# A two-layer decoder: BF16 pieces in the binary feed-forward, a new order in the dense cross-attention, prefetches moved

**Profile.** The page is one execution under the profiler, slowest core; times in us unless marked ns, Lnnn a source line. Parts: engine busy times, 40 slices in busy tenths (PEclk is TensorE's granted clock), DMA queues, the critical chain, the costliest instruction groups (busy, mean ns, idle before and its releaser), DMA issues. The chain is left out here.

```text
span 1914.0 us, 48607 instructions
## 1 busy us (share of the span) xinstructions
PE 1702.0 (89%) x16548; PEld 1277.1 (67%) x16548; DVE 1310.3 (68%) x4860; ACT 1000.8 (52%) x3354; POOL 762.4 (40%) x1377
## 2 busy tenths in 40 slices
PE   6999999999768899885998889569999999999698
PEld 5566666666445566554998677457777777776687
DVE  5799999999245555544887677357777777777322
ACT  3566666666223444344333455267676767674343
POOL 2344344344311111101111565166777777776122
PEclk9999999999879999997999999879999999999899
DMA  9533424323342222211100000356666666663200
GB/s 273 181 103 109 139 97 140 113 99 120 112 133 71 74 65 66 68 26 31 12 2 2 1 2 2 93 125 160 167 168 171 170 167 169 170 167 75 96 18 18
DMA packets 215931, 190.20 MB, mean 99 GB/s; under 512 B 148500, under 2 KB 190308, under 8 KB 215684
## 3 DMA queue, kind: packets, MB, share of 16 engines
q1 hardware_dynamic: 192964, 136.08, 25.9%
q10 hardware_dynamic: 22720, 51.00, 9.1%
HBM read 94.42 MB, written 76.28 MB: 89 GB/s over the span
## 5 line engine op out<-in xcount | busy, mean ns | idle before, releaser
L2507 POOL TENSOR_SCALAR l1xa_probs<-l1xa_probs,l1xa_inverse,l1xa_gain 112x282 f32<-112x282 f32 (+2 forms) x768 | 345.6, 471 | 167.9 <-DVE l1xa_inverse L2434 167.7
L1598 DVE TENSOR_REDUCE l0xa_less_old<-l0xa_ps_r 112x2 f32<-112x750 f32 x128 | 114.3, 935 | 117.9 <-PE l0xa_ps_r L1418 117.9
L2361 ACT ACTIVATE l1xa_probs<-l1xa_ps_s,l1xa_neg_max 112x282 f32<-112x282 f32 (+1 forms) x512 | 191.7, 385 | 0.0
L1142 POOL TENSOR_TENSOR l0sa_probs<-l0sa_kept,l0sa_exps 128x448 f32<-128x448 f32 x64 | 65.0, 1016 | 262.5 <-issue 190.8
L1086 DVE MATCH_REPLACE8 l0sa_left<-l0sa_top,l0sa_left 128x112 f32<-128x112 f32 x672 | 166.9, 258 | 0.7 <-issue 0.5
L2441 DVE COPY l1xa_probsT<-l1xa_ps_r 128x448 f32<-128x448 f32 x256 | 143.5, 616 | 23.6 <-PE l1xa_ps_r L2246 21.8
L2361 ACT ACTIVATE l1xa_probs<-l1xa_text,l1xa_neg_max 112x77 f32<-112x77 f32 x256 | 93.2, 364 | 118.2 <-DVE l1xa_neg_max L2426 118.2
L2246 PE MATMUL l1xa_ps_r<-all_ident,l1xa_probs 112*96 112x112 f32 (+2 forms) x1024 | 133.6, 276 | 19.4 <-DVE l1xa_probsT L2441 7.7
L896 PE MATMUL l0sa_ps_r<-l0sa_audio,ctxp_w_k_audio 128*128 128x282 f32 x512 | 138.4, 410 | 4.3 <-ACT l0sa_values L1038 4.1
L1084 DVE MAX8 l0sa_top<-l0sa_left 128x8 f32<-128x112 f32 x672 | 136.1, 261 | 0.4
L904 PE MATMUL l0sa_ps_r<-ctxp_w_v_audio,l0sa_audio 128*126 128x512 f32 (+1 forms) x288 | 135.7, 599 | 0.4
(11 more groups left out here) (270 smaller groups left out, 3996.1 us busy)
## 6 DMA issues: line engine op xcount, KB each, us to landing
scratch_k<-l0sa_keys SPq DMA_DIRECT2D x32, 750.0 KB, 4.1
l1xa_kT<-scratch_k ACTq DMA_DIRECT2D x64, 375.0 KB, 4.5
scratch_v_audio<-l0sa_values SPq DMA_DIRECT2D x32, 504.0 KB
scratch_rel<-l1xa_rel SPq DMA_DIRECT2D x32, 444.5 KB, 6.6
l1xa_v<-scratch_v_audio ACTq DMA_DIRECT2D x32, 384.0 KB
l1xa_skew<-scratch_rel SPq DMA_DIRECT2D x32, 269.5 KB, 3.5
scratch_spread<-l1xa_probs SPq DMA_DIRECT2D x64, 134.8 KB, 5.5
l0xa_context<-in_ctxT SPq DMA_DIRECT2D x16, 375.0 KB, 3.7
```

The source lines that it names most:

```text
L1598: nc.vector.tensor_reduce(less_old[:, b % 2, first:first + NQ + 1:NQ], banks(("query", n, half))[:S, :, 0:CTX], AX_X, ALU.max, negate=True ...
L2361: last = nc.scalar.activation(probs[:, n % PROBS, h, to:end], sources[j], ACT.Exp, bias=neg_max[:, n % 2, j, h:h + 1], accum_out=total[:, ...
L2507: last = nc.gpsimd.tensor_scalar(at, at, inverse[:, n % 2, j, h:h + 1], gain[:, j:j + 1], ALU.mult, ALU.mult)
```

**Starting point.**

| | us |
| --- | --- |
| median of 3 runs | 1918.6 |
| the profiled execution | 1915.82 |
| its span | 1914.0 |
| PE busy | 1702.0 (89%) |
| DVE busy | 1310.3 (68%) |
| ACT busy | 1000.8 (52%) |
| POOL busy | 762.4 (40%) |
| mean granted TensorE clock | 0.964 |

**Reference program.**

```python
def _L0_xattn_ref(q, k, v, W_q, W_k, W_v, W_o):      # 16 heads of 16, context of 375 rows
    Q = apply_rope(heads(q @ W_q.T)); K = apply_rope(heads(k @ W_k.T)); V = heads(v @ W_v.T)
    attn = softmax(einsum('bhqd,bhkd->bhqk', Q, K) / 4)
    return merge(einsum('bhqk,bhkd->bhqd', attn, V)) @ W_o.T

def _L1_ffn_ref(x, w1, b1, w2, b2):                  # 256 -> 1024 -> 256
    def _binarize(w):
        return mean(abs(w), axis=1, keepdims=True) * sign(w)
    h = gelu(einsum('bsd,hd->bsh', x, _binarize(w1)) + b1, approximate=False)
    return einsum('bsh,dh->bsd', h, _binarize(w2)) + b2

x = _layernorm(x + _L0_attn_ref(x, ...))             # top-32 self-attention
x = _layernorm(x + _L0_xattn_ref(x, ctx, ctx, ...))  # dense cross-attention
x = _layernorm(x + _L0_ffn_ref(x, ...))              # quantised feed-forward
x = _layernorm(x + _L1_attn_ref(x, ...))             # causal self-attention
x = _layernorm(x + _L1_xattn_ref(x, ctx, ...))       # relative cross-attention, 3 streams
x = _layernorm(x + _L1_ffn_ref(x, ...))              # binary feed-forward
```

**Change tried.** In the binary feed-forward both operands become BF16: the signs are written as BF16, and x and the hidden values are each cut into three BF16 pieces (first piece, remainder, second piece, remainder), whose products are summed in the same PSUM bank. The first product runs two batches ahead, the second has two banks. Its weights are loaded during the relative cross-attention, one load in four slots of that stage's second half. In the dense cross-attention projections and transposes move to other slots, ScalarE's wait for the constants moves from its start to its first use of them, and the prefetch for later stages goes out one load in two slots instead of all at slot 2. In the first stage one group of context loads is issued ahead of the loads of x.

```diff
@@ sparse_attention, loads @@
+            load_group(1)
             for i in range(1, B // X_GROUP):
...
-                if i == 1:
-                    load_group(1)
@@ cross_attention_rope, SyncE @@
-                if n == 2:
-                    for to, source in prefetch:
-                        sp.dma_start(to, source).then_inc(prefetched, 16)
+                if n >= NQ and n % 2 == 1 and n // 2 - NQ // 2 < len(prefetch):
+                    to, source = prefetch[n // 2 - NQ // 2]
+                    sp.dma_start(to, source).then_inc(prefetched, 16)
@@ cross_attention_rope, TensorE (the other engines follow this order) @@
                 if is_quad(n + LEAD):
                     scores_by_query(n + LEAD)
-                if i == 1 and is_batch(b - 1):
+                if i == 0 and is_batch(b + 3):
+                    project_q(b + 3)
+                if i == 1 and is_batch(b - 2):
+                    project_out(b - 2)
+                if i == 2 and is_batch(b - 1):
                     turn_back(b - 1)
-                if i == 2 and is_batch(b - 1):
-                    turn_output(b - 1)
                 if i == 2 and is_batch(b + 3):
                     project_k(b + 3)
-                    project_xT(b + 3)
-                if i == 3 and is_batch(b + 3):
-                    project_q(b + 3)
+                if i == 3 and is_batch(b - 1):
+                    turn_output(b - 1)
+                if i == 3 and is_batch(b + 4):
+                    project_xT(b + 4)
                 if i == 3 and is_batch(b + 1):
                     project_v(b + 1)
                 if is_quad(n):
                     scores_by_key(n)
-                if i == 3 and is_batch(b - 1):
-                    project_out(b - 1)
@@ cross_attention_rope, ScalarE @@
                 if b >= 2:
                     act.wait_ge(av_done, NQ * (b - 1))
+                else:
+                    act.wait_ge(ones_ready, 2)
...
-            act.wait_ge(ones_ready, 2)
@@ cross_attention_relative, SyncE @@
+                if n >= QUADS // 2 and n % 4 == 0 and (n - QUADS // 2) // 4 < len(prefetch):
+                    to, source = prefetch[(n - QUADS // 2) // 4]
+                    sp.dma_start(to, source).then_inc(prefetched, 16)
@@ ffn_binary, TensorE @@
                     for c in range(EC):
+                        for k in range(PARTS):
+                            last = nc.tensor.matmul(ps_h[m // HALF][:, m % HALF * S:(m % HALF + 1) * S],
+                                                    sign1[:, c, m * P:(m + 1) * P], x_parts[:, b % 2, k, c * S:(c + 1) * S],
...
+                    for k in range(PARTS):
+                        last = nc.tensor.matmul(ps_y[b % 2][:S, 0:E], parts[:, b % KEEP, k, m, :], sign2[:, m, :],
...
+            for b in range(B):
+                if is_batch(b + 3):
+                    turn_x(b + 3)
+                if is_batch(b + 2):
+                    up(b + 2)
                 down(b)
@@ ffn_binary, ScalarE: first piece of the hidden values, behind their four activations @@
+                nc.scalar.copy(flat(parts[:, b % KEEP, 0, half, :]), flat(hidden[:, b % 2, half, :])).then_inc(first, 1)
@@ ffn_binary, VectorE @@
+            def rest_of_hidden(b, i):
+                half = slice(HALF * i, HALF * i + HALF)
+                dve.wait_ge(first, 2 * b + i + 1)
+                wait(dve, third, 2 * (b - 1) + i + 1)
+                nc.vector.tensor_tensor(rest[:, i], flat(hidden[:, b % 2, half, :]), flat(parts[:, b % KEEP, 0, half, :]),
+                                        ALU.subtract).then_inc(less, 1)
+
+            def third_of_hidden(b, i):
+                half = slice(HALF * i, HALF * i + HALF)
+                dve.wait_ge(second, 2 * b + i + 1)
+                nc.vector.tensor_tensor(flat(parts[:, b % KEEP, 2, half, :]), rest[:, i],
+                                        flat(parts[:, b % KEEP, 1, half, :]), ALU.subtract).then_inc(third, 1)
...
+            for b in range(B):
+                if is_batch(b + 3):
+                    rest_of_x(b + 3)
+                if is_batch(b - 2):
+                    norm.apply(nc, dve, b - 2)
+                if is_batch(b + 3):
+                    third_of_x(b + 3)
+                if is_batch(b - 1):
+                    add_residual(b - 1)
+                if is_batch(b + 2):
+                    rest_of_hidden(b + 2, 0)
+                    rest_of_hidden(b + 2, 1)
+                    third_of_hidden(b + 2, 0)
+                    third_of_hidden(b + 2, 1)
@@ ffn_binary, GpSimd @@
+                if is_batch(b + 3):
+                    second_of_x(b + 3)
+                if is_batch(b - 1):
+                    norm.gpsimd(nc, pool, b - 1, passed_pool)
+                    add_bias(b)
+                if is_batch(b + 2):
+                    second_of_hidden(b + 2, 0)
+                    second_of_hidden(b + 2, 1)
```

More of the change, by code:

```diff
@@ L1357, in _ @@
                     swap_k(b + 3)
+                if i == 0 and is_batch(b + 3):
+                    swap_q(b + 3)
                 if i == 3 and is_batch(b + 1):
                     place_max(b + 1)
-                if i == 3 and is_batch(b + 3):
-                    swap_q(b + 3)
             sp.wait_ge(prefetched, 16 * len(prefetch))
@@ L2038, in cross_attention_relative_weights, with cross_attention_relative @@
     return w, loads
-def cross_attention_relative(nc, shared, name, weights, store):
+def cross_attention_relative(nc, shared, name, weights, store, prefetch):
     NQ = 4
@@ L2186, in _ @@
                     fetch_band(n - 1)
+                if n >= QUADS // 2 and n % 4 == 0 and (n - QUADS // 2) // 4 < len(prefetch):
+                    to, source = prefetch[(n - QUADS // 2) // 4]
+                    sp.dma_start(to, source).then_inc(prefetched, 16)
+            sp.wait_ge(prefetched, 16 * len(prefetch))
         @block.tensor
@@ L2528, in _, with ffn_binary_weights, ffn_binary @@
             norm.gpsimd(nc, pool, B - 1, passed_pool)
-def ffn_binary(nc, shared, name, a, out):
+def ffn_binary_weights(buf, a):
+    w = {"w1": buf.sb("w1", [P, EC, HID]), "bias1": buf.sb("bias1", [P, FC]), "w1_rows": buf.sb("w1_rows", [P, FC, E]),
+         "w2": buf.sb("w2", [P, FC, E]), "w2_rows": buf.sb("w2_rows", [P, EC, HID]), "bias2": buf.sb("bias2", [S, E])}
+    loads = [(w["w1"][:], a["L1_ffn_w1T"].rearrange("(c p) n -> p c n", p=P)),
+             (w["bias1"][:], a["L1_ffn_b1"]),
+             (w["w1_rows"][:], a["L1_ffn_w1"].rearrange("(c p) n -> p c n", p=P)),
+             (w["w2"][:], a["L1_ffn_w2T"].rearrange("(c p) n -> p c n", p=P)),
+             (w["w2_rows"][:], a["L1_ffn_w2"].rearrange("(c p) n -> p c n", p=P)),
+             (w["bias2"][:], a["L1_ffn_b2"].rearrange("(a n) -> a n", a=1).partition_broadcast(S))]
+    return w, loads
+def ffn_binary(nc, shared, name, weights, out):
     x, ident = shared["x"], shared["ident"]
     HALF = FC // 2
+    PARTS, KEEP = 3, 3
     with ExitStack() as ctx:
         buf = Buffers(nc, ctx, name, shared["semaphores"])
-        w1, w2 = buf.sb("w1", [P, EC, HID]), buf.sb("w2", [P, FC, E])
-        w1_rows, w2_rows = buf.sb("w1_rows", [P, FC, E]), buf.sb("w2_rows", [P, EC, HID])
+        w1, w2, w1_rows, w2_rows, bias1, bias2 = (
+            weights[n] for n in ("w1", "w2", "w1_rows", "w2_rows", "bias1", "bias2"))
+        sign1, sign2 = buf.sb("sign1", [P, EC, HID], BF16), buf.sb("sign2", [P, FC, E], BF16)
         negative = buf.sb("negative", [P, EC * HID])
@@ L2560, in ffn_binary, with is_batch, flat @@
             "prep", "signs_ready", "diag_ready", "row_raw", "row_ready"))
-        xs_ready, xT_raw, xT_ready, h_raw, gelu_done = (buf.sem(n) for n in (
-            "xs_ready", "xT_raw", "xT_ready", "h_raw", "gelu_done"))
+        xT_raw, x_first, x_less, x_second, x_third = (buf.sem(n) for n in (
+            "xT_raw", "x_first", "x_less", "x_second", "x_third"))
+        h_raw, gelu_done, first, less, second, third = (buf.sem(n) for n in (
+            "h_raw", "gelu_done", "first", "less", "second", "third"))
         y_raw, scaled, x_bias_ready, z_ready = (buf.sem(n) for n in ("y_raw", "scaled", "x_bias_ready", "z_ready"))
[L2566 to L2572, removed]
+        def is_batch(b):
+            return 0 <= b < B
+        def flat(piece):
+            return piece.rearrange("p m s -> p (m s)")
         block = ctx.enter_context(nc.Block())
@@ L2576, in _ @@
         def _(sp):
-            for (to, w), loaded in zip(loads, all_loaded):
-                sp.dma_start(to, w).then_inc(loaded, 16)
-            def store(b, first, last):
+            for b in range(B):
                 wait_apart(sp, norm.x_ready, b + 1, passed_sp)
-                sp.dma_start(out[bass.ds(b, 1)].rearrange("b s e -> s (b e)"), row_of(x, b)).then_inc(stored, 16)
-            sequences(sp, store)
+                sp.dma_start(out[b:b + 1].rearrange("b s e -> s (b e)"), row_of(x, b)).then_inc(stored, 16)
             sp.wait_ge(stored, 16 * B)
```

(133 more changed lines are left out.)

119 lines of the change are left out of this document (65 added, 54 removed).

**Predicted.** TensorE was taken to limit the binary feed-forward before, a VectorE and GpSimd round after. From 1918.6 us, 13 for that stage and 14 for the dense cross-attention gave 1891.6; predicted 1890 us, 1870 to 1908 in 8 of 10 cases.

**Effect.** The edit saved 1.7% of the run time.

The changed kernel takes 1883.65 us (median of 4 runs, 1881.86 to 1886.19), the kernel before 1916.38 us beside it: ratio 0.9833, 95% interval 0.9813 to 0.9853. That is 32.7 us less. The profiled execution took 1886.19 us, the slowest of the four; its span is 29.7 us shorter than that of before.

The account below looks back on a forecast made before the run.

Parts of the forecast that it names:

- a round of the other engines: Binary feed-forward: VectorE and GpSimd alternate in about 6.8 us a batch, setting the pace instead of TensorE.
- Net 0.6 us per batch: Dense cross-attention: projections fill TensorE's 1.12 us idle, less about 0.7 us for transposes; 9 us over 15 batches.
- ScalarE no longer waits for both memsets: 3 us.: Start of the dense cross-attention: ScalarE's first copy, which came after 14.50 us idle, is freed; 3 us.
- Prefetches spread out: 2 us.: Dense cross-attention: loads for later stages, issued spread out, free the small placements of queries; 2 us.
- the estimate of 0.65 for one: Binary feed-forward: a GpSimd copy of 448 elements, estimated at 0.65 us from 0.40 us for 256 elements.
- the steady part with its deeper lead: Binary feed-forward, batch after batch: 0.6 us less per batch, near 9 us in all.
- A wait of 6.46 us for the load falls away, 4 us net.: Binary feed-forward: weights already on the chip remove the 6.46 us load wait; splitting gives some back, 4 us net.
- TensorE's own price: Binary feed-forward: 48 and 24 BF16 products cost at most 2.85 and 3.12 us a batch, about 5.5 us with extras.
- The slow side, "1927 us": Binary round takes 9 us instead of 6.8 (+35 us), new order brings as many waits as it removes; slower: 0.04.
- "Zero": Prefetch inside the relative cross-attention and one load moved in the first stage: taken to change the time by zero.

**Why the prediction was right, and which terms were mis-sized.**

Forecast were 1890 us (1870 to 1908) and a gain of 27 us, 13 in the binary feed-forward and 14 in the dense cross-attention. Measured were 1883.65 us and 32.7 us. The direction and the two main mechanisms were right (projections filling TensorE's waits, and a round of the other engines as the new limit of the binary stage), the split was not: by the traces the dense cross-attention gave 22.0 us (18.5 to 22.0 with three more profiles of the same code) and the binary stage 9.3. One was put too low and the other too high, so that the total came out closer than its parts is partly luck.

**The main cause** is the new order in the dense cross-attention. With the old order put back alone, the kernel took 1902.6 us, 19 us above the changed kernel; by the traces 15 to 18 of them lie in this stage (363.7 us against 345.5 to 349.0). The projections of q and of the output moved into the two slots in which TensorE had waited for the row maxima: the wait of 1.12 us ahead of the scores by key is filled with the 1.15 us of the q projection, a second wait of 0.40 us one slot later is filled by the output projection, and the period of a batch fell from 20.78 to 19.88 us.

- *"Net 0.6 us per batch"*, from a wait of 1.12 us less 0.7 us for the transposes, which is 0.4. It was 0.90. The second wait, 0.40 us, was not counted, and the price set against them was too high: the transpose of x, which now follows the transposed output through the same bank, waits 0.44 us for ScalarE's copy, not 0.7.
- *"ScalarE no longer waits for both memsets: 3 us."* This is the step whose mechanism was wrong. The start became 3.4 to 4.5 us shorter, but not for that alone. With the old order and the moved wait it takes 46.5 us to the first scores by key, with the new order and the old wait 47.5, before 46.8, and with both 42.2 to 43.4 in five profiles. The new order puts x and q ahead of k on TensorE, where they fill the time until the context arrives; with ScalarE held back until 514.38, the projection of k stands behind them and starts at 516.67 instead of 511.87. I had priced the wait and not seen that it pays only with the order.
- *"Prefetches spread out: 2 us."* With all eleven loads issued at slot 2 again, the kernel took 1892.5 us, 8.9 us more by the medians. The placement of the row maxima was ready at 565.6 and issued at 572.36, behind the loads in SyncE's queue; TensorE stood 4.50 us and ran at the lower clock afterwards. I had priced a delay of small transfers and not the clock: 24 products took 1.61 us instead of 0.92, at a granted clock of 0.50, and from 580 to 600 us it was still 0.78. The burst also costs more with the new order: with the old order the first two batches take 45.6 us with it and 41.4 without, with the new one 50.0 and 41.6 to 42.0. Whether the full queue or the load on the DMA engines did it was not separated.
- These terms don't add up to 22 us, as each was taken away alone and the order and the wait share the start.

**The binary stage.** That a round between VectorE and GpSimd would set its pace, and not TensorE, was right: with a third of TensorE's products left out, its two groups shrank by 0.78 and 0.88 us and the period stayed 7.08 us, and with GpSimd's addition of the bias moved behind its copies the period fell to 6.92. The chain that ended last ran through TensorE before and holds none of its work after. The round was put at 6.8 us, without the sum of its steps; it is 7.08. The copies were overpriced (1.06 us for two, against 1.3 by the estimate of 0.65 for one), and what the 6.8 us left out is that the two engines slow each other: the inverse deviation takes 0.43 + 0.80 us while VectorE subtracts, and 0.22 + 0.57 in the last batches, where it doesn't. So the steady part with its deeper lead gave 7.4 us (117.0 to 109.6) instead of 9.

- *"A wait of 6.46 us for the load falls away, 4 us net."* The way to the second product of the first batch became 1.9 us shorter. With the weights loaded ahead but FP32 kept, it was 3.9 us shorter (22.3 to 18.4) and the stage 135.6 us. The first products of the first two batches then took 6.65 and 5.35 us (granted clock 0.55 and 0.68) against 5.96 and 3.72 (0.62 and 1.00), so that part of the wait came back as slower TensorE work. With BF16 pieces the way was 1.9 us longer again: the splitting stands in it, and the first products of three batches instead of two. Which of these costs how much was not separated.
- *TensorE's own price*, at most 2.85 and 3.12 us a batch, was 2.53 and 2.79. The trace has two matmul records for each FP32 product. An FP32 product of 112 columns took 3.80 / 16 = 0.24 us, three BF16 ones 2.53 / 16 = 0.16; of 256 columns 3.62 / 8 = 0.45 and 2.79 / 8 = 0.35. The Trainium skill, FP8 and Floating Point Precision, section TensorE Precision Notes, counts four passes for a true FP32 product. With one pass for a BF16 product, an estimate from that is three quarters for three of them; the trace agrees for the wide shape (0.77) and does better for the narrow one (0.67).
- *The slow side, "1927 us"*: 1891.6 + 35 is that already; with the 9 us that the new order would lose as well it would have been 1936.
- *"Zero"* for the prefetch inside the relative cross-attention: from its first projection of q to the start of the binary stage it takes 552.0 us against 551.3. The six other kernels, all with that prefetch, took 548.6 to 554.8, so that 0.7 us can't be told from zero. The load moved in the first stage was not run alone; that stage ends at 507.8 us before and 507.7 after.

**What to carry to other kernels.**

Place work whose inputs have long been ready into the slots in which the bounding engine waits, and read the gain from that engine's waits, not from its busy share: 2.3 us of projections moved into waits of 1.12 and 0.40 us were worth 0.9 us a batch. When a matmul stage is relieved by splitting its operands, price the round of the engines that split them; here a third of TensorE's products could go without any change of the time. And keep bursts of prefetches out of a queue that also issues small transfers on the path.

**What the runs showed of the hardware.**

- VectorE and GpSimd slow each other. VectorE's two subtractions with both inputs in SBUF took 1.48 us beside GpSimd's copies that run for part of that time (one of the two took 0.61 us where it ran alone), and 2.01 beside GpSimd's addition, which took 1.09 us instead of 0.72. The Trainium skill, SBUF — State Buffer, section Who interferes with whom, says that a VectorE instruction with two SBUF inputs contends with a GpSimd instruction that reads SBUF; the trace agrees.
- The clock differs between executions of the same instructions. In the changed kernel's profile the first batch of the dense cross-attention took 18.66 us, at a granted clock of 1.00 from 555 to 575 us. In three kernels that differ from it only in the binary stage it took 21.33 to 21.39 us, at 0.85 to 0.86; there the clock was 0.50, the lower of its two levels, from 555 to 560 us. TensorE had stood 1.11 us just before in both; timeline of the changed kernel, then of the kernel in which GpSimd adds the bias behind its copies:

```profile
554.69 0.92 PE L1431 MATMUL l0xa_ps_r<-l0xa_q_strip,l0xa_k_strip 32*125 32x112 f32 x24 [1.11 <-DVE l0xa_less_old L1601]
```

```profile
554.51 1.62 PE L1431 MATMUL l0xa_ps_r<-l0xa_q_strip,l0xa_k_strip 32*125 32x112 f32 x24 [1.11 <-DVE l0xa_less_old L1601]
```

Why it fell in some executions and not in others stays open. A stage compared by one profile of each kernel is uncertain by some 3 us for this, and a difference is read best between profiles with the same clock in the same stretch.
- A lower clock cost nothing where TensorE wasn't the limit: with two of three products it was granted 0.83 to 0.91 from 1795 to 1855 us, in the changed kernel 1.00, and the period was 7.08 us in both. Busy time of each engine (PE, PEld, DVE, ACT, POOL), granted clock, DMA share and GB/s in one stretch, first of the kernel with two products, then of the changed kernel:

```profile
1815.00:1835.00 20.00, 13.88 (x142) 12.51 (x139) 13.82 (x31) 12.47 (x32) 10.09 (x18) 0.83 0.05 14
```

```profile
1815.00:1835.00 20.00, 15.45 (x213) 14.08 (x212) 14.26 (x33) 11.61 (x30) 9.10 (x16) 1.00 0.07 19
```
